# Sharing the scaling of the mixture between VectorE and ScalarE, with one score sum per slot

**Profiler page.** How to read it: one execution, slowest core, us unless ns; L and a number is a source line. 1 busy time by engine, 2 the same in 40 slices (tenths; PEclk the granted TensorE clock), 3 DMA queues, 4 the chain that set the end, 5 groups by cost and what they waited for, 6 DMA issues and landing times.

```text
span 954.7 us, 12017 instructions
## 1 busy us (share of the span) xinstructions
PE 711.2 (74%) x3910; PEld 536.3 (56%) x3910; DVE 607.1 (64%) x876; ACT 279.3 (29%) x663; POOL 666.2 (70%) x509
## 2 busy tenths in 40 slices
PE   6479999978878889888765677665457925869991
PEld 4368776646556555455444455333247915869991
DVE  4466899999999999999877866955554200000006
ACT  3132332222222222222212111111126612445551
POOL 5939799999999988888854654687731677535442
PEclk9598999999999998889987677777778976979996
DMA  9910011111111111111010100011131624656676
GB/s 263 161 44 23 23 45 45 45 44 45 46 43 35 36 43 45 45 44 45 7 35 3 37 27 19 27 45 44 43 94 54 169 74 135 174 146 176 182 217 239
DMA packets 56515, 73.14 MB, mean 77 GB/s; under 512 B 7156, under 2 KB 32804, under 8 KB 56456
## 3 DMA queue, kind: packets, MB, share of 16 engines
q1 hardware_dynamic: 50728, 62.76, 24.0%
q0 software_dynamic: 4544, 9.38, 2.8%
q10 hardware_dynamic: 1184, 0.24, 0.1%
HBM read 34.72 MB, written 16.66 MB: 54 GB/s over the span
## 4 chain that ended last, share of the span: by engine, by line
DVE 39%; PE 30%; POOL 11%; issue 10%; DMA 6%; ACT 4%; SPq 1%; ACTq 0%; POOLq 0%; DVEq 0%
DVE terms L1328 10%; PE ps_h L960 9%; DVE score L1268 8%; PE ps_h L1089 5%; PE ps_v L971 5%; PE ps_y L1100 5%; POOL sorted_h L635 4%; DVE ps_y L1274 4%; POOL prod L595 3%; DVE terms L1333 3%; DMA prod<-sorted_h 3%; POOL q_sb L604 1%; DVE ps_y L1315 1%; DVE z L1304 1%; DMA left<-ident_row 1%
## 5 line engine op out<-in xcount | busy, mean ns | idle before, releaser
L960 PE MATMUL ps_h<-terms,eye 128*128 128x512 f32 x480 | 249.7, 676 | 101.6 <-DVE terms L1328 101.5
L595 POOL TENSOR_TENSOR prod<-left,keys 128x768 f32<-128x768 f32 x160 | 286.6, 1817 | 20.1 <-DMA left<-ident_row 16.0
L960 PEld LDWEIGHTS ps_h<-terms,eye 128*128 128x128 f32 x480 | 99.3, 218 | 225.8 <-issue 214.1
L1328 DVE TENSOR_TENSOR terms<-att,ps_v 128x1024 f32<-128x1024 f32 x120 | 139.0, 1212 | 32.4 <-PE ps_v L971 32.2
L1268 DVE TENSOR_REDUCE score<-prod 128x48 f32<-128x1536 f32 x80 | 137.1, 1744 | 33.5 <-POOL prod L595 33.5
L604 POOL TENSOR_TENSOR q_sb<-left,z 128x512 f32<-128x512 f32 x80 | 99.7, 1268 | 77.8 <-DVE z L1304 77.7
L648 POOL DMA_INDIRECT back_y<-prod,back_row x78 | 77.3, 991 | 104.6 <-ACT prod L874 81.2
L818 ACT ACTIVATE z_sq<-ps_h 128x512 f32<-128x512 f32 x80 | 47.8, 597 | 287.4 <-PE ps_h L960 287.4
L1440 DVE TENSOR_TENSOR v_sb<-v_sb,q_sb 128x1024 f32<-128x1024 f32 x4 | 4.9, 1227 | 188.3 <-DMA q_sb<-back_y 188.3
L971 PEld LDWEIGHTS ps_v<-w_scan,both_t 128*128 128x128 f32 x640 | 83.3, 206 | 22.5 <-issue 14.1
L1089 PE MATMUL ps_h<-rows_t,w_now 128*128 128x128 f32 x624 | 88.0, 287 | 5.4 <-DMA w_now<-in_L_ffn_w_dram 5.4
(11 more groups left out here) (189 smaller groups left out, 925.6 us busy)
## 6 DMA issues: line engine op xcount, KB each, us to landing
w_now<-in_L_ffn_w_dram SPq DMA_DIRECT2D x78, 256.0 KB, 2.9
left<-q_sb SPq DMA_DIRECT2D x36, 224.0 KB
prod<-sorted_h SPq DMA_DIRECT2D x18, 260.0 KB, 3.5
sorted_h<-terms SPq DMA_DIRECT2D x2, 1300.0 KB, 21.8
sorted_h<-terms SPq DMA_DIRECT2D x2, 1235.0 KB, 19.7
x_sb<-in_L_attn_x_dram SPq DMA_DIRECT2D x4, 512.0 KB, 6.3
v_sb<-back_y SPq DMA_DIRECT2D x4, 512.0 KB, 5.2
q_sb<-back_y SPq DMA_DIRECT2D x4, 512.0 KB, 6.9
```

What stands on the lines that cost most here:

```text
L595: tt(prod[:, n % 2, :, l], l4[:, :, l:l + 1, :].to_broadcast([P, J, KEYS, HD]), keys[:], ALU.mult).then_inc(pool_prod, 1)
L960: last = nc.tensor.matmul(ps_h[:, half], eye[:], terms[:, half * J // 2:(half + 1) * J // 2, :, m], start=(m == 0), stop=(m == KEYS - 1))
L1328: last = tt(terms[:, :, :, m], att[:, s, :, :, m:m + 1].to_broadcast([P, J, LANES, HD]), v4[:, :, 1 + m:2 + m].to_broadcast([P, J, LANES, ...
```

**Starting point.**

- median of 3 runs: 951.66 us (949.91 to 960.87)
- profiled execution: its time, its span: 956.54 us, 954.7 us
- busy over the span: PE 711.2 us (74%), DVE 607.1 (64%), ACT 279.3 (29%), POOL 666.2 (70%)
- busy from 180 to 240 us: PE 50.84, DVE 58.62, ACT 14.66, POOL 54.52
- mean granted TensorE clock: 0.86; from 180 to 240 us 0.97

**Reference program.**

```python
def _combine(left, right, W):                     # (B, T, C), 4 lanes of 32 channels
    q = left.reshape(B, T, LANES, hd)
    k = right.reshape(B, T, LANES, hd)
    v = ((left + right) @ W).reshape(B, T, LANES, hd)
    scores = jnp.einsum('btld,btmd->btlm', q, k) * hd ** (-0.5)
    att = jax.nn.softmax(scores, axis=-1)
    z = jnp.einsum('btlm,btmd->btld', att, v)
    denom = (1.0 + jnp.arange(LANES, dtype=z.dtype))[None, None, :, None]
    z = _rms_norm(z) / denom                       # rms over the 32 channels of a lane
    return left + z.reshape(B, T, C)

def _pscan2(x, W, identity):
    d = 1
    while d < T:                                   # 10 levels
        shifted = jnp.concatenate([ident, x[:, :-d]], axis=1)
        x = _combine(shifted, x, W)
        d *= 2
    return x
```

**Modification.** In stages whose successor does not wait for its neighbour (stages 0 to 29), VectorE scales slots 0 to 3 (the first PSUM bank) in one instruction, and ScalarE scales slots 4 to 7 (the second bank) with 16 activations, one per slot and lane, each with its factor of `root` as the scale operand. A new semaphore `rest_scaled` reports the latter. GpSimd's finishing of a stage is split in two, with the product of lane 2 between the halves, and TensorE adds the terms of the first bank ahead of those of the second. For stages that are not late VectorE sums the products of all four lanes in one instruction, where it was two of two lanes.

```diff
--- before.py
+++ after.py
@@ -17,6 +17,7 @@
 
 
 
+import itertools
 from contextlib import ExitStack
 
 import concourse.bass as bass
@@ -80,6 +81,12 @@
 
     def waits_for_neighbour(n):
         return before(n) == n - 2 and n >= 2
+
+    def shared_scale(n):
+        return n + 1 < STAGES and not waits_for_neighbour(n + 1)
+
+    def shared_count(n):
+        return sum(shared_scale(m) for m in range(n + 1))
     SA, CA, GA, SB, CB, GB = range(6)
 
     with ExitStack() as ctx:
@@ -259,6 +266,7 @@
             sem("arg_ready"), sem("guess_ready"), sem("root_ready"), sem("own_scaled"), sem("half_ready"),
             sem("state_ready"))
 
+        rest_scaled = sem("rest_scaled")
         w_out_ready, qv_ready, scaled2_ready, h2_ready = (
             sem("w_out_ready"), sem("qv_ready"), sem("scaled2_ready"), sem("h2_ready"))
         lead_ready, second_exp, chosen_ready, place_ready, weight_ready, back_row_ready = (
@@ -595,13 +603,16 @@
                     tt(prod[:, n % 2, :, l], l4[:, :, l:l + 1, :].to_broadcast([P, J, KEYS, HD]), keys[:],
                        ALU.mult).then_inc(pool_prod, 1)
 
-            def finish(n):
+            def finish(n, half):
 
                 b, level = order[n]
-                pool.wait_ge(own_scaled, n + 1)
-                for half, ready in ((0, half_ready), (1, state_ready)):
-                    at = slice(half * J // 2, (half + 1) * J // 2)
-                    tt(q_sb[:, b, at], left[:, n % LEFTS, at], z[:, n % 2, at], ALU.add).then_inc(ready, 1)
+                if half == 0:
+                    pool.wait_ge(own_scaled, n + 1)
+                elif shared_scale(n):
+                    pool.wait_ge(rest_scaled, shared_count(n))
+                at = slice(half * J // 2, (half + 1) * J // 2)
+                tt(q_sb[:, b, at], left[:, n % LEFTS, at], z[:, n % 2, at],
+                   ALU.add).then_inc((half_ready, state_ready)[half], 1)
 
             def qv(b):
                 pool.wait_ge(state_ready, order.index((b, LEVELS - 1)) + 1)
@@ -705,13 +716,17 @@
                     products(n + 1, range(0, 2))
                 run_beside(n, {"scatter_early": scatter})
                 if 1 <= n <= STAGES:
-                    finish(n - 1)
+                    finish(n - 1, 0)
+                if n + 1 < STAGES and not waits_for_neighbour(n + 1):
+                    products(n + 1, range(2, 3))
+                if 1 <= n <= STAGES:
+                    finish(n - 1, 1)
                 if n + 1 < STAGES:
                     if waits_for_neighbour(n + 1):
                         differences(n + 1)
                         products(n + 1, range(LANES))
                     else:
-                        products(n + 1, range(2, LANES))
+                        products(n + 1, range(3, LANES))
                 if n + 2 < STAGES and not waits_for_neighbour(n + 2):
                     differences(n + 2)
                 run_beside(n, {"scatter": scatter, "back": back, "shift": shift, "qv": qv})
@@ -818,6 +833,17 @@
                     nc.scalar.activation(z_sq[:, half * J // 2:(half + 1) * J // 2].rearrange("p j c -> p (j c)"),
                                          ps_h[:, half], ACT.Square, scale=float(HD) ** -0.5).then_inc(zsq_ready, 1)
 
+            def scale_rest(n):
+
+                s = n % 2
+                act.wait_ge(root_ready, n + 1)
+                for j in range(J // 2, J):
+                    for l in range(LANES):
+                        at = slice(l * HD, (l + 1) * HD)
+                        last = nc.scalar.activation(z[:, s, j, at], ps_h[:, 1, (j - J // 2) * P + l * HD:(j - J // 2) * P + (l + 1) * HD],
+                                                    ACT.Copy, scale=root[:, s, j, l:l + 1])
+                last.then_inc(rest_scaled, 1)
+
             def both_out(n):
                 if n >= 1:
                     act.wait_ge(v_full, v_use[order[n - 1]] + 1)
@@ -891,6 +917,8 @@
                     run_beside(n - 1, does)
                 if n + 1 < STAGES and not waits_for_neighbour(n + 1):
                     both_out(n + 1)
+                if 1 <= n < STAGES and shared_scale(n - 1):
+                    scale_rest(n - 1)
                 if n < STAGES:
                     square_out(n)
                 if n + 1 < STAGES and waits_for_neighbour(n + 1):
@@ -949,18 +977,20 @@
 
             def add_terms(n):
 
+                shared = n >= 1 and shared_scale(n - 1)
                 if n >= 1:
                     pe.wait_ge(own_scaled, n)
-                for m in range(KEYS):
+                for m, half in ((0, 0), (1, 0), (0, 1), (1, 1), (2, 0), (2, 1)) if shared else itertools.product(range(KEYS), range(2)):
                     if m < KEYS - 1:
                         pe.wait_ge(terms_ready, (KEYS - 1) * n + m + 1)
                     else:
                         pe.wait_ge(v_free, v_use[order[n]] + 1)
-                    for half in range(2):
-                        last = nc.tensor.matmul(ps_h[:, half], eye[:], terms[:, half * J // 2:(half + 1) * J // 2, :, m],
-                                                start=(m == 0), stop=(m == KEYS - 1))
-                        if m == KEYS - 1:
-                            last.then_inc(z_full, 1)
+                    if shared and (m, half) == (0, 1):
+                        pe.wait_ge(rest_scaled, shared_count(n - 1))
+                    last = nc.tensor.matmul(ps_h[:, half], eye[:], terms[:, half * J // 2:(half + 1) * J // 2, :, m],
+                                            start=(m == 0), stop=(m == KEYS - 1))
+                    if m == KEYS - 1:
+                        last.then_inc(z_full, 1)
 
             def products(src_t, rhs, key, width, t_key):
 
@@ -1266,7 +1296,7 @@
 
                 dve.wait_ge(pool_prod, LANES * n + lanes.stop)
                 nc.vector.tensor_reduce(score[:, n % 2, :, lanes, 1:], prod[:, n % 2, :, lanes], AX,
-                                        ALU.add).then_inc(summed, 1)
+                                        ALU.add).then_inc(summed, (lanes.stop - lanes.start) // 2)
 
             def mean_square(n):
 
@@ -1301,9 +1331,10 @@
 
                 s = n % 2
                 dve.wait_ge(root_ready, n + 1)
-                tt(z[:, s].rearrange("p j (l d) -> p j l d", l=LANES),
-                   ps_h[:].rearrange("p a (j l d) -> p (a j) l d", l=LANES, d=HD),
-                   root[:, s].rearrange("p j (l d) -> p j l d", d=1).to_broadcast([P, J, LANES, HD]),
+                slots = J // 2 if shared_scale(n) else J
+                tt(z[:, s, 0:slots].rearrange("p j (l d) -> p j l d", l=LANES),
+                   ps_h[:].rearrange("p a (j l d) -> p (a j) l d", l=LANES, d=HD)[:, 0:slots],
+                   root[:, s, 0:slots].rearrange("p j (l d) -> p j l d", d=1).to_broadcast([P, slots, LANES, HD]),
                    ALU.mult).then_inc(own_scaled, 1)
 
             def weights_of_mix(n):
@@ -1446,9 +1477,8 @@
             for n in range(positions):
                 late = n < STAGES and waits_for_neighbour(n)
                 if n < STAGES:
-                    sum_products(n, slice(0, 2))
+                    sum_products(n, slice(0, 2 if late else LANES))
                     if not late:
-                        sum_products(n, slice(2, LANES))
                         soften(n)
                 if 1 <= n <= STAGES:
                     k = mean_square(n - 1)
```

**Predicted.** The prediction took VectorE to bound the slots, GpSimd close behind. The single sum's wait and ScalarE's share made 13.7 us a slot, 1.25 us more over 30 slots: 951.7 + 37 = 989 us, range 970 to 1012.

**Effect.** Run time went up by 3.6%.

The changed kernel takes 987.42 us (median of 4 runs, 983.63 to 988.99); the kernel before, 952.69 us beside it (949.91 to 960.87). The ratio is 1.036, interval 1.032 to 1.039: slower by 34.7 us. The profiled execution spans 985.9 us, before 954.7 us.

What follows compares the result with a forecast made beforehand.

Steps and rivals of the forecast that it cites:

- What bounds the slot: VectorE, busy 58.62 of 60 us between 180 and 240 us, bounds a slot of 12.45 us; GpSimd is close behind.
- The slot with one sum: VectorE's single sum waits for GpSimd's four lanes: next mean square at 240.7 instead of 239.66, slot about 13.5 us.
- ScalarE's part: Sixteen activations behind the transposes' copy take 3.2 to 5.9 us after the root, delaying lane 3's product 0 to 2 us.
- the second bank's additions on TensorE: TensorE's four additions of the second bank start late too, because of ScalarE's scalings; no size of their own.
- The sum: Whole forecast: 13.7 us a slot, 1.25 us more over 30 slots, +37 us on 951.7, giving 989 us.
- The way to the faster side: GpSimd's products in time as slots drift apart; only VectorE's relief counts: 16 us less, 935 us; chance 0.04 (over 2% faster).

**Why the prediction was right.**

**The main cause of the loss is the single score sum.** It waits for the products of all four lanes, and the last of them stands in GpSimd's program behind both additions of the state, which wait for the scaling. In the kernel before, VectorE summed lanes 0 and 1 (1.7 us) while GpSimd made the last product. Put into the kernel before by itself, the single sum makes it 989.9 us where it was 953.5; taken out of the changed kernel, it brings that from 987.4 to 965.0.

A slot is the time from one scaling on VectorE to the next, one stage of the scan; the floor of a kernel is the length of its shortest slots.

**What bounds the slot.** The prediction took VectorE as the bound, busy 58.62 of 60 us, with a slot of 12.45 us and GpSimd just in time, and said that VectorE would idle for what it was relieved of. The bound was right. In the changed kernel VectorE's scaling falls from 1.22 to 0.69 us, and 1.56 us of waiting for GpSimd's product comes in front of the sum: the 0.53 us of relief, and the 1.0 us by which the slot grows.

**The slot with one sum.** The prediction went round from the scaling, over GpSimd's additions and products, the sum and the softmax steps, to the next mean square 1.0 us later than before, a slot of about 13.5 us. Measured: 13.49 to 13.51 us in 16 of 29 slots, against 12.45. Over 29 slots this is 29 x 1.04 = 30 us of the 35.7 that the stretch became longer.

**ScalarE's part: the step that failed.** The prediction let the sixteen scalings take 3.2 to 5.9 us, and by their length add 0 to 2 us a slot; it took 0.2. They take 2.95 us from the first start to the last end, below that whole range, and by their length they add nothing: where they start 0.4 us after the root they are done 0.4 us before GpSimd wants them. What does cost is when they start. The prediction named the copy of the next transposes ahead of them on ScalarE, but put no wait on it. In the slots in which TensorE brings those transposes late the scalings start late behind the copy, and slots of 14.1 to 17 us come of it. With the scalings ahead of that copy the slots behind the first stay within 13.5 to 13.8 us and the kernel takes 978.3 us. So this order costs 9.1 us in the changed kernel, 0.38 us a slot (14.03 against 13.65 on average) where 0.2 was taken. The prediction also had the second bank's additions on TensorE start late, with no term of their own. Once the single sum is out of the way they count: the round of copy, scalings, second bank's additions, next values, next transposes and copy again holds the slots of the kernel with two sums at 13.12 us on average, and with the scalings ahead of the copy they average 12.39 us, 965.0 us against 941.8.

**The sum.** The prediction said 1.25 us a slot over 30 slots, 37 us in all, and 989 us. The slots became 14.03 - 12.80 = 1.23 us longer on average over 29 of them, and the time 987.4. That the total is so close is in part luck, as two errors cancel. The prediction took all slots of before at 12.45 us, but they average 12.80, while with one sum and the scalings ahead of the copy they average 13.65, near their floor: between these two the single sum costs 0.85 us a slot, not 1.05. The late scalings cost 0.38, not 0.2.

What lifts the slots of before above 12.45 us is mostly TensorE's clock, which the prediction left out. The 29 slots take 10.1 us more than 29 x 12.45. In ten of them part of the additions ran at 1.2 GHz; these ten take 12.65 to 14.16 us and hold 5.9 of the 10.1 us, and the first slot holds 3.2. One of 14.09 us, in the timeline of the kernel before:

```profile
358.07 8.22 PE L960 MATMUL ps_h<-terms,eye 128*128 128x512 f32 x12 [2.56 <-DVE terms L1328]
...
366.96 1.23 DVE L1274 TENSOR_REDUCE ps_y<-z_sq 128x32 f32<-128x1024 f32 x1 [1.55 <-ACT z_sq L818]
```

The additions took 8.22 us, at a granted clock of 0.64 from 357.8 to 366.1 us, where those at 232.40 took 5.41 us at 1.00, and VectorE waited 1.55 us for the squares that follow from them. Where VectorE waits for GpSimd's product in every slot, this hardly shows: with one sum and the scalings ahead of the copy such slots are at most 0.3 us over the floor.

**The way to the faster side.** It was said that with GpSimd's products in time only VectorE's relief of 0.55 us a slot would count, 935 us. The changed kernel doesn't get there, but most of its parts come near: with two sums again and the scalings ahead of the copy the kernel takes 941.8 us, 1.1% under the one before, with slots down to 11.92 us. The relief is real and is 0.53 us of the floor, 0.41 of the average. In the changed kernel it was lost to the sum and to the place of the copy.

**What to carry to other kernels.**

Merging two instructions into one saved 0.06 us a slot here, but it moved the start of all their work to the last input: look which operand is made last, by whom, and whether the first part used to fill the time until then. When work goes to an engine with room, ask what stands ahead of it in that engine's program; here a copy that waited for transposes cost 9 us with one sum and 23 us with two, and the engine was busy only 37% of the span. Delays that overlap show their worth only when they are undone together: alone the place of the copy brought 9 us and the sum 22, both together 46. And a sum of steps that lands on the measured time can still have a step wrong: look at the average and at the shortest slots of both kernels, and not at the total alone.

**What the runs showed of the hardware.**

- Small activations that follow one another overlap. The record of one 128x32 activation with a scale operand lasts 345 ns on average, but sixteen go through in 2.95 us: each starts 0.17 us after the one before it, and ends 178 ns after it. On the chain of waits they stand with 2.85 us. The Trainium skill, "ScalarE: Activation LUTs", section "What ACT_TABLE_LOAD costs", gives 186 ns + 0.833 ns per element, 93 ns more for each pointer operand, and an overlap of 93 ns between neighbours; an estimate by that page is 306 ns for one and 213 ns apart. The measurement decides: the records here are longer, and the step from one end to the next is 35 ns shorter.
- Half of VectorE's scaling out of PSUM (128x512 for 128x1024) takes 0.69 us for 1.22 us, so halving it gives back 0.53 us, not 0.61.
- One sum of 128x3072 elements takes 3.35 us; two of 128x1536, one behind the other, 3.41 us. The merge saved 0.06 us of VectorE's time a slot.
- The stretch of 120 to 480 us has a granted TensorE clock of 0.94 before, at 308.85 us of TensorE busy, and of 0.90 changed, at 306.54 us. That TensorE waits more in a slot did not bring a higher clock. In the changed kernel one set of additions took 8.46 us at 209.54, at a granted clock of 0.50 (1.2 GHz) until 215.7, and a later one 5.60 us at 237.66, at 1.00 (2.4 GHz), in another slot of the same kind of work. A spell of the lower clock lengthened slots of the kernel before by 0.2 to 1.7 us; with the single sum put into that kernel by itself, no slot behind the first is more than 0.3 us over 14.0. What the clock alone is worth in the changed kernel was not tried.
